# Opening loads of a cross-attention layer: two weights and two biases issued by ScalarE, context rows first on SP, a semaphore more

## The chip, the core and the metric

The program runs on one core of one Trainium2 chip. The metric is the device time of that core in microseconds for one execution of the whole program. One program holds the whole layer: every input is loaded once, everything between lies in the core's own memories (SBUF, and eight banks of PSUM for what TensorE writes), and the result is stored once. The engines (TensorE, VectorE, ScalarE, GpSimd) and SyncE, which here only issues transfers, each work through a list of instructions in its written order and meet by semaphores. A transfer is issued by SyncE (SP's queue) or by ScalarE (its own queue) and adds 16 to a semaphore when all of it has landed.

## The reference

A gated layer: cross-attention of 2048 query rows to 1601 context rows (256 columns each), then a feed-forward part in which each row picks two of eight experts. Everything is in float32. Cut to what matters:

```python
x = x + tanh(g_xattn) * xattn(layernorm(x), ctx_1024)
x = x + tanh(g_ffn) * ffn(layernorm(x))

def xattn(x, c):
    q, k, v = x @ Wq.T + bq, c @ Wk.T + bk, c @ Wv.T + bv
    attn = softmax(q @ k.T / 16)
    return (x + attn @ v) @ Wo.T + bo

def ffn(x):                       # E = 8 experts, K = 2, R = 64
    gates, idx = top_k(x @ Wg.T + bg, 2)
    h = gelu(einsum('nd,erd->enr', x, W1))
    out = 2.0 * einsum('enr,edr->ned', h, W2)
    return sum over the two chosen experts of softmax(gates) * out
```

## The kernel before

Rows lie on the 128 partitions. The 1601 context rows make 12 full tiles of 128 rows and a rest of 65; the 2048 query rows make 16 tiles, which the attention takes in 8 groups of two. To multiply in float32 at TensorE's faster rate the kernel splits each operand in a high part (a rounded copy, written by ScalarE) and a low part (the rest, written by VectorE) and adds three products (the helper `three`, lines 467 to 471).

The kernel never makes queries and keys apart. It multiplies Wk and Wq first (`wkq`, line 499), so that the keys' side is one projection of the context (`KQ`), and the scores are the normalized x times `KQ`. The same is done for Wv and Wo. After that come the scores, the softmax and the weighing, group by group, and then the feed-forward part, tile by tile. From the key projection on, TensorE goes from one matmul to the next.

The edit lies in the opening. Each engine has its own written order there.

- **SyncE** issues the loads, one behind the other, without a wait: the first four context tiles `ctx_nat` in two loads of two tiles (line 334, both count on the semaphore `ctx0`), `wk` and `wq` (lines 335 and 336, both on `wkq`), four more context tiles (`ctx1`, line 337), the last four and the rest of 65 rows (`ctx2`, lines 338 and 339), `wo`, `wv`, the short vectors bv and bo, the first half of x (`x0`), the two gates, the second half of x, and what the router needs.
- **ScalarE** issues two loads ahead of its table load: bq, as a column of `wq` (line 869, semaphore `bq`), and bk (line 870). Both are short vectors laid out over the partitions, element by element, so each is 256 packets of 4 bytes. Then it copies the transposed context (`ctxT_hi`, `ctx_high`, line 875) out of PSUM, and the product of the weights (`wkq_hi`, line 881).
- **TensorE** runs seven warm-up matmuls on a tile of ones (line 490; a float32 matmul is two instructions), transposes two context tiles per `transpose_ctx` (line 483, four transposes each), twice, then the product of Wk and Wq (line 499), then the other five `transpose_ctx`, then the small products with bk (line 510), a transpose (line 516), and the key projection (lines 469 to 471). Its waits there are these:

```python
piece, count_of = ((("ctx0", 32),) * 2 + (("ctx1", 16),) * 2 + (("ctx2", 32),) * 3)[g]
pe.wait_ge(ld[piece], count_of)
...
pe.wait_ge(ld["wkq"], 32)
pe.wait_ge(ld["bq"], 16)
```

So both of the first two `transpose_ctx` wait for all four tiles, and the product waits for Wk, Wq and bq.

- **VectorE** writes the tile of ones, waits for bq and spreads it (`bq_wide`, line 1127), and then makes the low parts (`ctxT_lo`, line 1132; `wkq_lo`, line 1140) in the order of ScalarE's copies. The fifth and sixth `transpose_ctx` reuse the PSUM banks of the first two and wait for those low parts.

Of the kernel before, what the change touches and what calls it, by code (L numbers as in the profile page):

```python
# [31 lines left out]
P = 128  # L32
# [4 lines left out]
def flamingo_layer(nc, x, ctx_1024, g_xattn, g_ffn, Wq, bq, Wk, bk, Wv, bv, Wo, bo, Wg, bg, W1, W2, out):  # L37
    SQ, D = x.shape[1], x.shape[2]
# [25 lines left out]
    with ExitStack() as ctx:  # L64
        def sb(name, shape, dt=F32):
            return ctx.enter_context(nc.sbuf_tensor(name, shape, dt))
# [4 lines left out]
        def sem(name):  # L71
            return ctx.enter_context(nc.semaphore(name))


        X = sb("X", [P, TILES * D])
        ident = sb("ident", [P, P])
        warm = sb("warm", [P, P])
        ctx_nat = sb("ctx_nat", [P, KT, D])
# [4 lines left out]
        wq = sb("wq", [P, DC, D + 1])  # L83
        w_kv = sb("w_kv", [P, 2, DC, D])
        w_out = sb("w_out", [P, 2, DC, D])
        wk, wv = w_kv[:, 0], w_kv[:, 1]
        wo, woT = w_out[:, 0], w_out[:, 1]
# [21 lines left out]
        gates = sb("gates", [P, 2])  # L109
# [43 lines left out]
        def reuse(w):  # L153
# [24 lines left out]
        B = bank("B")  # L178


        ld = {n: sem("ld_" + n) for n in ("wkq", "bq", "bk", "ctx0", "ctx1", "ctx2", "wo", "wv", "bvo", "gates",
                                          "x0", "x1", "w1", "w2", "wg")}
        s_ident0 = sem("ident_zero"); s_ident = sem("ident_ready")
        s_const = sem("constants_ready")
# [57 lines left out]
        def key_rows(n):  # L242
            return P if n < FULL else REST
# [37 lines left out]
        def ctx_bank(g):  # L281
            return (*S, S[0], S[1], B)[g]
# [37 lines left out]
        x_rows = x[0].rearrange("(p t) d -> p (t d)", t=TILES)  # L320
        out_rows = out[0].rearrange("(p t) d -> p (t d)", t=TILES)

        def column(v):
            return v.rearrange("(a p) -> p a", p=P)

        def row(v):
            return v.rearrange("(a d) -> a d", a=1)

        @block.sync
        def _(sp):  # L330
            full = ctx_1024[0, 0:FULL * P, :].rearrange("(p n) d -> p n d", n=FULL)
            third = FULL // 3
            for n in range(0, third, 2):
                sp.dma_start(ctx_nat[:, n:n + 2, :], full[:, n:n + 2, :]).then_inc(ld["ctx0"], 16)
            sp.dma_start(wk, Wk.rearrange("(a p) d -> p a d", p=P)).then_inc(ld["wkq"], 16)
            sp.dma_start(wq[:, :, 0:D], Wq.rearrange("(a p) d -> p a d", p=P)).then_inc(ld["wkq"], 16)
            sp.dma_start(ctx_nat[:, third:2 * third, :], full[:, third:2 * third, :]).then_inc(ld["ctx1"], 16)
            sp.dma_start(ctx_nat[:, 2 * third:FULL, :], full[:, 2 * third:FULL, :]).then_inc(ld["ctx2"], 16)
            sp.dma_start(ctx_nat[0:REST, FULL, :], ctx_1024[0, FULL * P:KEYS, :]).then_inc(ld["ctx2"], 16)
            sp.dma_start(wo, Wo.rearrange("(a p) d -> p a d", p=P)).then_inc(ld["wo"], 16)  # L340
            sp.dma_start(wv, Wv.rearrange("(a p) d -> p a d", p=P)).then_inc(ld["wv"], 16)
            n = TILES // 2 * D
            with nc.allow_non_contiguous_dma(reason="short vectors"):
                sp.dma_start(bv_col[:], column(bv)).then_inc(ld["bvo"], 16)
                sp.dma_start(bo_row[:], row(bo)).then_inc(ld["bvo"], 16)
                sp.dma_start(X[:, 0:n], x_rows[:, 0:n]).then_inc(ld["x0"], 16)
                for i, g in enumerate((g_xattn, g_ffn)):
                    sp.dma_start(gates[:, i:i + 1], row(g).to_broadcast([P, 1])).then_inc(ld["gates"], 16)
                sp.dma_start(X[:, n:2 * n], x_rows[:, n:2 * n]).then_inc(ld["x1"], 16)
                sp.dma_start(wg[:], Wg).then_inc(ld["wg"], 16)  # L350
                sp.dma_start(bg_wide[:], row(bg).to_broadcast([P, E])).then_inc(ld["wg"], 16)
            sp.wait_ge(s_wvo_mm, 1)
            sp.dma_start(w1, W1.rearrange("e r d -> (e r) d").rearrange("(a p) d -> p a d", p=P)
                         ).then_inc(ld["w1"], 16)
            sp.wait_ge(s_vb_mm, 1)
            for dc in range(DC):
                sp.dma_start(w2[:, dc, :, :], W2[:, dc * P:(dc + 1) * P, :].rearrange("e p r -> p e r")
                             ).then_inc(ld["w2"], 16)

            for t in range(0, TILES - 2, 2):  # L360
                sp.wait_ge(s_final, t + 2)
                sp.dma_start(out_rows[:, t * D:(t + 2) * D], X[:, t * D:(t + 2) * D]).then_inc(s_out, 16)
            for t in range(TILES - 2, TILES):
                sp.wait_ge(s_final, t + 1)
                sp.dma_start(out_rows[:, t * D:(t + 1) * D], X[:, t * D:(t + 1) * D]).then_inc(s_out, 16)
            sp.wait_ge(s_out, 16 * (TILES // 2 + 1))
# [99 lines left out]
        def _(pe):  # L466
# [5 lines left out]

            def transpose_ctx(g):

                piece, count_of = ((("ctx0", 32),) * 2 + (("ctx1", 16),) * 2 + (("ctx2", 32),) * 3)[g]
                pe.wait_ge(ld[piece], count_of)
                if g in (4, 5):
                    pe.wait_ge(s_cT_lo, g - 3)
                for jc in range(DC):
                    for n in [n for n in (2 * g, 2 * g + 1) if n < KT]:  # L480
                        k = key_rows(n)
                        at = jc * 2 * P + (n - 2 * g) * P
                        mm = pe.transpose(ctx_bank(g)[:, at:at + k], ctx_nat[0:k, n, jc * P:(jc + 1) * P],  # L483
                                          ident[0:k, 0:k])
                mm.then_inc(s_cT, 1)
# [3 lines left out]
            for _ in range(WARM_UP):  # L489
                pe.matmul(A[0][:, 0:P], warm[:], warm[:], start=True, stop=True)  # L490
            pe.wait_ge(s_ident, 1)
            transpose_ctx(0)
            transpose_ctx(1)

            pe.wait_ge(ld["wkq"], 32)
# [6 lines left out]
            for g in range(2, 7):  # L502
                transpose_ctx(g)
# [361 lines left out]

        @block.scalar
        def _(act):
            with nc.allow_non_contiguous_dma(reason="short vectors"):
                act.dma_start(wq[:, :, D], column(bq)).then_inc(ld["bq"], 16)
                act.dma_start(bk_col[:], column(bk)).then_inc(ld["bk"], 16)  # L870
# [160 lines left out]
            g = GROUPS - 1  # L1031
# [468 lines left out]
```

## Time and profile before

| | us |
|---|---|
| median of 3 runs | 273.07 |
| lowest and highest of them | 272.9 and 273.97 |
| the profiled execution's own time | 274.29 |
| its span, first to last instruction | 272.5 |
| TensorE busy in the span | 262.9 (96%) |
| VectorE busy | 201.9 (74%) |
| ScalarE busy | 164.9 (61%) |
| GpSimd busy | 112.8 (41%) |

The profile is one execution; times in it count from the span's first instruction. A row of a timeline gives the start, the duration, the engine (a q behind its name: the engine's sequencer, which issues a transfer), the source line, the operation, what it writes and what it reads, the shapes and how many instructions the row merges; in brackets stands how long the engine had been idle and what ended that. The chain of waits is followed back from the last instruction, at each step to what released it. Matmuls are pipelined, so the end of one overlaps the next; the distance from start to start is what one costs.

### The profile page before, as it was taken

The numbers are of one execution on the slowest core, as the hardware profiler recorded it, in microseconds if no ns is written. First come the engines' busy times: TensorE is split into PE (matmuls) and PEld (weight loads), VectorE is DVE, ScalarE is ACT, GpSimd is POOL, SyncE is SP. The second block draws the span as 40 slices with busy tenths as digits, with TensorE's granted clock in tenths as the row PEclk, the third lists the DMA queues.
The fourth block names the chain that finished last, engine by engine and source line by source line (L and its number), as shares of the span: only waits on it lengthen the run. The fifth ranks groups of instructions, "written<-read, shape, count | busy, mean of one in ns | idle before, by whom it ended". The sixth has DMA issues, their size and how long they took to land.

```text
span 272.5 us, 5772 instructions
## 1 busy us (share of the span) xinstructions
PE 262.9 (96%) x2112; PEld 257.4 (94%) x2112; DVE 201.9 (74%) x503; ACT 164.9 (61%) x380; POOL 112.8 (41%) x146
## 2 busy tenths in 40 slices
PE   6999989989999999999999999999989999999995
PEld 6898989988999999999999999999979999999994
DVE  0699687888877788688688677777677397777784
ACT  2555744997584775776667665666485354555540
POOL 2013420465266177167257345337577153222221
PEclk9999999999999999999999999999999999999999
DMA  6930500000000000000000000000000001111112
GB/s 184 384 140 9 146 4 0 2 0 1 2 0 2 0 2 2 2 0 2 0 2 0 0 2 1 2 0 2 1 0 2 0 2 38 43 38 41 38 40 81
DMA packets 7228, 8.32 MB, mean 31 GB/s; under 512 B 3670, under 2 KB 5536, under 8 KB 6944
## 3 DMA queue, kind: packets, MB, share of 16 engines
q1 hardware_dynamic: 6656, 7.95, 8.6%
q8 instruction: 17, 0.28, 0.5%
q14 instruction: 11, 0.09, 0.1%
q10 hardware_dynamic: 544, 0.00, 0.1%
HBM read 5.85 MB, written 2.10 MB: 29 GB/s over the span
## 4 chain that ended last, share of the span: by engine, by line
PE 86%; DVE 6%; ACT 4%; DMA 2%; issue 1%; SPq 0%; ACTq 0%
PE S L469 13%; PE S L471 12%; PE S L470 12%; PE A L469 11%; PE A L471 11%; PE A L470 11%; DVE max_parts L1211 4%; DMA ctx_nat<-in_ctx 2%; ACT sT_odd L933 1%; PE S L483 1%; PE T L706 1%; PE B L737 1%; PE A L737 1%; DVE max_part L1219 1%; PE T L469 1%
## 5 line engine op out<-in xcount | busy, mean ns | idle before, releaser
L469 PE MATMUL A<-VO_hi,pT_hi 128*128 128x258 f32 (+1 forms) x208 | 60.2, 289 | 0.5 <-DVE X L1256 0.5
L469 PE MATMUL S<-xnT_hi,KQ_hi 128*128 128x256 f32 (+1 forms) x208 | 59.3, 285 | 0.5 <-DVE w1T_lo L1271 0.5
L471 PE MATMUL A<-VO_hi,pT_lo 128*128 128x258 f32 (+1 forms) x208 | 58.8, 282 | 0.0
L470 PE MATMUL A<-VO_lo,pT_hi 128*128 128x258 f32 (+1 forms) x208 | 58.7, 282 | 0.0
L471 PE MATMUL S<-xnT_hi,KQ_lo 128*128 128x256 f32 (+1 forms) x208 | 58.5, 281 | 0.0
L470 PE MATMUL S<-xnT_lo,KQ_hi 128*128 128x256 f32 (+1 forms) x208 | 58.3, 280 | 0.0
L411 POOL TENSOR_TENSOR pT_lo<-ctx_nat,pT_hi 128x512 fp32r<-128x512 f32 (+1 forms) x28 | 33.8, 1215 | 47.2 <-ACT pT_hi L947 47.2
L411 POOL TENSOR_TENSOR pT_lo<-sT_odd,pT_hi 128x512 fp32r<-128x512 f32 (+1 forms) x28 | 33.9, 1215 | 37.5 <-ACT pT_hi L947 37.5
L469 PEld LDWEIGHTS A<-VO_hi,pT_hi 128*128 128x128 f32 (+1 forms) x208 | 39.2, 189 | 0.7 <-issue 0.7
L470 PEld LDWEIGHTS A<-VO_lo,pT_hi 128*128 128x128 f32 (+1 forms) x208 | 39.5, 190 | 0.0
L469 PEld LDWEIGHTS S<-xnT_hi,KQ_hi 128*128 128x128 f32 (+1 forms) x208 | 38.3, 184 | 1.2 <-DVE w1T_lo L1271 0.7
L471 PEld LDWEIGHTS A<-VO_hi,pT_lo 128*128 128x128 f32 (+1 forms) x208 | 39.3, 189 | 0.0
L470 PEld LDWEIGHTS S<-xnT_lo,KQ_hi 128*128 128x128 f32 (+1 forms) x208 | 38.5, 185 | 0.0
L471 PEld LDWEIGHTS S<-xnT_hi,KQ_lo 128*128 128x128 f32 (+1 forms) x208 | 38.3, 184 | 0.0
L1211 DVE TENSOR_REDUCE max_parts<-sT_odd 128x256 f32<-128x1024 f32 (+1 forms) x12 | 26.4, 2200 | 11.9 <-ACT sT_odd L933 11.9
L1211 DVE TENSOR_REDUCE max_parts<-ctx_nat 128x256 f32<-128x1024 f32 (+1 forms) x12 | 26.2, 2187 | 11.0 <-ACT ctx_nat L933 11.0
L933 ACT ACTIVATE ctx_nat<-S,key_bias 128x256 f32<-128x256 f32 (+1 forms) x52 | 21.8, 470 | 16.6 <-PE S L471 16.4
L933 ACT ACTIVATE sT_odd<-S,key_bias 128x256 f32<-128x256 f32 (+1 forms) x52 | 22.1, 476 | 15.4 <-PE S L471 15.2
L448 POOL TENSOR_TENSOR ctx_nat<-ctx_nat,expert_gate 128x512 f32<-128x512 f32 x14 | 14.6, 1045 | 33.3 <-DVE expert_gate L1399 33.3
L947 ACT ACTIVATE pT_hi<-sT_odd 128x512 fp32r<-128x512 f32 (+1 forms) x28 | 16.6, 598 | 7.0 <-PE A L471 6.9
L469 PE MATMUL S<-w1T_hi,ctxT_hi 128*128 128x260 f32 x64 | 18.6, 290 | 1.3 <-issue 1.3
L947 ACT ACTIVATE pT_hi<-ctx_nat 128x512 fp32r<-128x512 f32 (+1 forms) x28 | 16.8, 605 | 4.8 <-PE A L471 4.7
(207 smaller groups left out, 658.5 us busy)
## 6 DMA issues: line engine op xcount, KB each, us to landing
X<-in_x SPq DMA_DIRECT2D x2, 1024.0 KB, 8.3
out<-X SPq DMA_DIRECT2D x7, 256.0 KB, 2.0
ctx_nat<-in_ctx SPq DMA_DIRECT2D x2, 512.0 KB, 5.8
ctx_nat<-in_ctx SPq DMA_DIRECT2D x2, 256.0 KB, 3.8
w_kv<-in_L_ffn_W SPq DMA_DIRECT2D x1, 512.0 KB, 3.8
w_out<-in_L_ffn_W SPq DMA_DIRECT2D x2, 256.0 KB, 4.3
w_kv<-in_L_xattn_Wk SPq DMA_DIRECT2D x1, 256.0 KB, 4.7
wq<-in_L_xattn_Wq SPq DMA_DIRECT2D x1, 256.0 KB, 5.0
```

What stands on the lines that cost most here:

```text
L411: pool.tensor_tensor(piece_part(pT_lo, i), piece_part(sT[g % 2], i), f32(piece_part(pT_hi, i)), ALU.subtract).then_inc(s_pT_lo, 1)
L448: pool.tensor_tensor(hid[:, par], hid[:, par], expert_gate[:, par, :].unsqueeze(2).to_broadcast([P, E, R]), ALU.mult).then_inc(s_gated, 1)
L469: pe.matmul(dst, lhs_hi, rhs_hi, start=first, stop=False)
L470: pe.matmul(dst, lhs_hi, rhs_lo, start=False, stop=False)
L471: return pe.matmul(dst, lhs_lo, rhs_hi, start=False, stop=last)
L483: mm = pe.transpose(ctx_bank(g)[:, at:at + k], ctx_nat[0:k, n, jc * P:(jc + 1) * P], ident[0:k, 0:k])
L706: mm = pe.transpose(z_bank(t)[:, dc * P:(dc + 1) * P], zb[:, par, dc * P:(dc + 1) * P], ident[:])
L737: mm = pe.transpose(hidden_bank(t)[:, et * P:(et + 1) * P], flat[:, et * P:(et + 1) * P], ident[:])
L933: act.activation(sT[g % 2][0:k, n, :], S[slot(g, i) % 4][0:k, j * Q:(j + 1) * Q], ACT.Identity, bias=key_bias[0:k, n:n + 1]).then_inc(s_co ...
L947: act.activation(piece_part(pT_hi, i), piece_part(sT[g % 2], i), ACT.Copy).then_inc(s_pT_hi, 1)
L1211: dve.reduce_max(max_parts[:, s, :], sT[g % 2][:, n0:n1, :].rearrange("p n q -> p q n"), AX_X).then_inc(s_set, 1)
L1219: dve.reduce_max(max_part[:], max_parts[:].rearrange("p s q -> p q s"), AX_X).then_inc(s_fold, 1)
```

## The change

Three edits in the opening, nothing else. SyncE no longer issues Wk and Wq; ScalarE issues them, ahead of bq and bk. The second of the two loads of the first four context tiles counts on a semaphore of its own, `ctx0b`, and the first `transpose_ctx` waits for the first load alone, the second for the second. On SyncE's list the two gates now stand ahead of the first half of x.

```diff
-            for n in range(0, third, 2):
-                sp.dma_start(ctx_nat[:, n:n + 2, :], full[:, n:n + 2, :]).then_inc(ld["ctx0"], 16)
-            sp.dma_start(wk, Wk.rearrange("(a p) d -> p a d", p=P)).then_inc(ld["wkq"], 16)
-            sp.dma_start(wq[:, :, 0:D], Wq.rearrange("(a p) d -> p a d", p=P)).then_inc(ld["wkq"], 16)
+            sp.dma_start(ctx_nat[:, 0:2, :], full[:, 0:2, :]).then_inc(ld["ctx0"], 16)
+            sp.dma_start(ctx_nat[:, 2:third, :], full[:, 2:third, :]).then_inc(ld["ctx0b"], 16)
...
-                sp.dma_start(X[:, 0:n], x_rows[:, 0:n]).then_inc(ld["x0"], 16)
                 for i, g in enumerate((g_xattn, g_ffn)):
                     sp.dma_start(gates[:, i:i + 1], row(g).to_broadcast([P, 1])).then_inc(ld["gates"], 16)
+                sp.dma_start(X[:, 0:n], x_rows[:, 0:n]).then_inc(ld["x0"], 16)
...
-                piece, count_of = ((("ctx0", 32),) * 2 + (("ctx1", 16),) * 2 + (("ctx2", 32),) * 3)[g]
+                piece, count_of = ((("ctx0", 16), ("ctx0b", 16)) + (("ctx1", 16),) * 2 + (("ctx2", 32),) * 3)[g]
...
         def _(act):
+            act.dma_start(wk, Wk.rearrange("(a p) d -> p a d", p=P)).then_inc(ld["wkq"], 16)
+            act.dma_start(wq[:, :, 0:D], Wq.rearrange("(a p) d -> p a d", p=P)).then_inc(ld["wkq"], 16)
             with nc.allow_non_contiguous_dma(reason="short vectors"):
                 act.dma_start(wq[:, :, D], column(bq)).then_inc(ld["bq"], 16)
```

SyncE's list from its start to the first half of x, before (`w_kv` holds Wk and Wv, `w_out` holds Wo; `wq` is Wq with the column for bq):

```order
L334 DMA ctx_nat<-in_ctx 128x512 x2
L335 DMA w_kv<-in_L_xattn_Wk 128x2x256
L336 DMA wq<-in_L_xattn_Wq 128x2x256
L337 DMA ctx_nat<-in_ctx 128x1024
L338 DMA ctx_nat<-in_ctx 128x1024
L339 DMA ctx_nat<-in_ctx 65x256
L340 DMA w_out<-in_L_xattn_Wo 128x2x256
L341 DMA w_kv<-in_L_xattn_Wv 128x2x256
L344 DMA bv_col<-in_L_xattn_bv 128x2x1
L345 DMA bo_row<-in_L_xattn_bo 1x256
L346 DMA X<-in_x 128x2048
```

The same stretch now:

```order
L333 DMA ctx_nat<-in_ctx 128x512
L334 DMA ctx_nat<-in_ctx 128x512
L335 DMA ctx_nat<-in_ctx 128x1024
L336 DMA ctx_nat<-in_ctx 128x1024
L337 DMA ctx_nat<-in_ctx 65x256
L338 DMA w_out<-in_L_xattn_Wo 128x2x256
L339 DMA w_kv<-in_L_xattn_Wv 128x2x256
L342 DMA bv_col<-in_L_xattn_bv 128x2x1
L343 DMA bo_row<-in_L_xattn_bo 1x256
L345 DMA gates<-in_g_xattn 128x1
L345 DMA gates<-in_g_ffn 128x1
L346 DMA X<-in_x 128x2048
```

Wk and Wq have gone, every context load has moved up by two places behind the first two, and the gates have come ahead of x.

ScalarE's list from its start to the first copies out of PSUM, before:

```order
L869 DMA wq<-in_L_xattn_bq 128x2x1
L870 DMA bk_col<-in_L_xattn_bk 128x2x1
L871 ACT_TABLE_LOAD
L875 ACTIVATE ctxT_hi<-S 128x2x256 x2
L881 ACTIVATE wkq_hi<-T 128x256
```

And now:

```order
L866 DMA w_kv<-in_L_xattn_Wk 128x2x256
L867 DMA wq<-in_L_xattn_Wq 128x2x256
L869 DMA wq<-in_L_xattn_bq 128x2x1
L870 DMA bk_col<-in_L_xattn_bk 128x2x1
L871 ACT_TABLE_LOAD
L875 ACTIVATE ctxT_hi<-S 128x2x256 x2
L881 ACTIVATE wkq_hi<-T 128x256
```

The two biases and the table load now stand behind the two weights. TensorE's and VectorE's lists are the same as before but for the second `transpose_ctx`, which waits for `ctx0b`.

## Rows read from the trace of the kernel before

**Rows 1.** The page: busy time per engine, and granted clock in 40 slices.

```profile
PE 262.9 (96%) x2112; PEld 257.4 (94%) x2112; DVE 201.9 (74%) x503; ACT 164.9 (61%) x380; POOL 112.8 (41%) x146
...
PEclk9999999999999999999999999999999999999999
```

**Rows 2.** Chain of waits, opening: start us, us, what held the chain.

```profile
1.17 4.13 DMA ctx_nat<-in_ctx
...
14.20 0.19 PE S L469
...
23.86 1.73 PE A L571 x8
```

**Rows 3.** Timeline of TensorE, first 12 us.

```profile
1.04 3.35 PE L490 MATMUL A<-warm 128*128 128x128 f32 x14 [1.04 <-DVE warm L1123]
5.43 1.94 PE L483 MATMUL S<-ident,ctx_nat 128*128 128x128 f32 x8 [1.04 <-DMA ctx_nat<-in_ctx]
7.19 2.08 PE L499 MATMUL T<-wq,w_kv 128*128 128x257 f32 x4
9.06 1.71 PE L499 MATMUL A<-wq,w_kv 128*128 128x257 f32 x4
10.61 1.91 PE L483 MATMUL S<-ident,ctx_nat 128*128 128x128 f32 x16
```

**Rows 4.** Busy time by stretch; the last three columns: granted clock, DMA share, GB/s.

```profile
6.00:8.00 2.00, 2.00 (x9) 1.69 (x8) 0.69 (x1) 1.20 (x2) 0.00 (x0) 1.00 1.04 415
```

**Rows 5.** Transfers from 0 to 5.5 us: GB/s in 40 slices, ScalarE's queue.

```profile
GB/s 0 0 0 0 0 0 0 0 0 0 0 0 15 149 164 134 104 149 283 358 196 90 120 61 105 30 90 105 224 238 298 313 270 232 203 143 180 313 343 417
...
q10 hardware_dynamic: 544, 0.00, 5.4%
```

**Rows 6.** Line 334, the two loads of the first four context tiles.

```profile
DMA to landing us min/median/max: 3.4/3.8/4.1
```

**Rows 7.** Timeline of SyncE's issues.

```profile
0.72 0.87 SPq L334 DMA_DIRECT2D ctx_nat<-in_ctx  x2
...
2.11 0.47 SPq L336 DMA_DIRECT2D wq<-in_L_xattn_Wq  x1
2.62 0.47 SPq L337 DMA_DIRECT2D ctx_nat<-in_ctx  x1
...
4.43 0.57 SPq L340 DMA_DIRECT2D w_out<-in_L_xattn_Wo  x1
...
6.49 0.35 SPq L346 DMA_DIRECT2D X<-in_x  x1
```

**Rows 8.** Transfers by line: count, KB each, median us from issue to landing.

```profile
X<-in_x SPq DMA_DIRECT2D x2, 1024.0 KB, 8.3
...
ctx_nat<-in_ctx SPq DMA_DIRECT2D x2, 512.0 KB, 5.8
...
wq<-in_L_xattn_Wq SPq DMA_DIRECT2D x1, 256.0 KB, 5.0
w_out<-in_L_xattn_Wo SPq DMA_DIRECT2D x1, 256.0 KB, 6.3
...
wq<-in_L_xattn_bq ACTq DMA_DIRECT2D x1, 1.0 KB, 3.6
```

**Rows 9.** Timeline of ScalarE, first 2 us.

```profile
0.72 0.46 ACTq L869 DMA_DIRECT2D wq<-in_L_xattn_bq  x1
...
1.73 1.28 ACT L871 ACT_TABLE_LOAD   x1 [1.73 <-issue]
```

**Rows 10.** Timeline of VectorE: copy of bq, low parts, first read of x.

```profile
4.30 0.29 DVE L1127 COPY bq_wide<-wq 128x256 f32<-128x256 f32 x1 [3.30 <-DMA wq<-in_L_xattn_bq]
...
9.80 0.42 DVE L1140 TENSOR_TENSOR wkq_lo<-T,wkq_hi 128x256 fp32r<-128x256 f32 x1
...
11.88 2.48 DVE L1132 TENSOR_TENSOR ctxT_lo<-S,ctxT_hi 128x512 fp32r<-128x512 f32 x4 [0.16 <-ACT ctxT_hi L875]
...
18.39 0.75 DVE L1169 BATCH_NORM_STATS2 x_bn<-X 128x6 f32<-128x256 f32 x2
```

More of the change, by code:

```diff
@@ L178, in flamingo_layer @@
         B = bank("B")
-        ld = {n: sem("ld_" + n) for n in ("wkq", "bq", "bk", "ctx0", "ctx1", "ctx2", "wo", "wv", "bvo", "gates",
+        ld = {n: sem("ld_" + n) for n in ("wkq", "bq", "bk", "ctx0", "ctx0b", "ctx1", "ctx2", "wo", "wv", "bvo", "gates",
                                           "x0", "x1", "w1", "w2", "wg")}
```

## The prediction

> **What bounds the kernel now.** I read the page's busy table first, then the chain of waits, then the first 14 us in the timeline of each engine. TensorE is busy for 96% of the span [rows 1], and the edit touches nothing behind the loads, so it can only move the point from which TensorE runs without a stop. The chain of waits shows where that is: it goes back to a load of context rows, 4.13 us from its issue at 1.17, and from then on it stays on TensorE [rows 2]. In TensorE's own timeline the warm-up runs from 1.04 for 3.35 us, until 4.39; the transposes of the first four context tiles start at 5.43, so there is a hole of 1.04 us; then the transposes, the product of Wk and Wq (7.19 to 10.61, 3.42 us), and the transposes of the other tiles follow without a break [rows 3]. The first matmul of the key projection ends the chain's opening part at 14.20 [rows 2].
>
> The second thing to see there is the clock. The granted clock reads full through the whole span [rows 1], yet eight transposes take 1.94 us and sixteen of the same shape take 1.91 us [rows 3]: the first ones ran at 1.2 GHz, the later ones at 2.4. The product runs at the low level nearly to its end: its first half takes 1.87 us from start to start (7.19 to 9.06), its second 1.55. At the high level eight matmuls of 256 columns take 1.73 us [rows 2]; that is what the product (eight of 257) would cost there, 1.69 us less than 3.42. Before the clock rose, TensorE had worked without a break since 5.43; the warm-up alone, with the hole behind it, had not brought it.
>
> Third, the transfers. In the first 5.5 us they stand far below what they later reach: 415 GB/s between 6 and 8 us [rows 4], but in the slices from 2.9 to 3.85 us (0.1375 us each) about 86 GB/s [rows 5]. In that time ScalarE's queue, q10, moves its 544 packets of bq and bk, which hold almost no bytes. Against 415 GB/s the trough loses 0.96 x (1 - 86/415) = 0.76 us.
>
> **The change, part by part.** I take the sum against the profiled execution and carry the difference over to the median of the runs: that execution took 274.29 us with a span of 272.5, the median is 273.07.
>
> First tiles: four transposes now wait for the first 256 KB alone. Today the two pieces land 3.4 and 4.1 us after their issues at 0.72 and 1.17 [rows 2, 6, 7], so at about 4.1 and 5.30. If the first still lands by 4.39, the transposes follow the warm-up at once and TensorE's hole of 1.04 us closes there. Each four cost 0.97 us at the low level, so the second four run from 5.36 to 6.33, and their piece lands about then (5.30 today, with Wk now beside it). Neither part is a gain by itself: what TensorE wins here it can keep only if the product's operands are there at 6.33.
>
> The product waits for Wk, Wq and bq. Today Wq, issued at 2.11 and landed 5.0 us later, is there at 7.1 and sets the start at 7.19; bq landed long before, at 4.3 (issue 0.72 + 3.6) [rows 3, 7 to 9]. Now bq stands behind Wk and Wq on ScalarE's queue. The bytes ahead of Wq (first four tiles, Wk, Wq) are the same 1,024 KB, so Wq lands at 7.1 if nothing else changes and at 7.1 - 0.76 = 6.35 if the trough goes away, because bq and bk no longer come first. Behind Wq, bq may have to let the next context rows pass (512 KB on SP's queue, landed today at 2.62 + 5.8 = 8.4 [rows 7, 8]): then 8.4, or 7.65 without the trough. So bq lies between 6.35 and 8.4. I take 7.2: the trough mostly gone, bq half behind those rows. The product then starts where it does today, change 0.0 us, with bounds of -0.85 and +1.2.
>
> The Trainium skill, page "DMA: Bandwidth & Descriptors", section "Queues, rings and completion order", says that each DMA engine takes turns between the queues a packet at a time. By whole loads in turn bq would come behind the context rows, at 7.65 without the trough, and the sum would be 0.45 us worse; by small turns it would come at 6.35. No row here has two queues with large loads at once.
>
> The clock: TensorE now works without a break from 1.04 to 6.33, warm-up and transposes in one. That the clock is at the high level when the product begins, and that a pause of under 1 us ahead of it does not take that back, is my choice; the rows show only the rise after work without a break. The product then costs 1.73 us in place of 3.42: -1.69 us. Bounds: 0 (the clock stays low through the product) and -2.2 (the second four transposes run fast as well, 0.97 to 0.48).
>
> The rest of the context: the transposes of the ninth context tile on would start at 7.2 + 1.73 + 0.44 = 9.37 (0.44 being a quarter of the sixteen at the high level, which end 1.75 us later than they start; 11.05 today) and wait for all rows. Today Wo, next in SP's queue, lands at 4.43 + 6.3 = 10.7 [rows 7, 8]; less its own 256 KB at 415 GB/s [rows 4], 0.63 us, the last context rows are there at about 10.1, and at 9.3 without the trough. I take 9.5: +0.15 us, bounds 0 and +0.75.
>
> Hidden parts. Two more issues on ScalarE (SP's of the same loads lie 0.51 us apart, from 2.11 to 2.62 [rows 7]) move its table load from 1.73 by 1.0 us; it takes 1.28 us and would end at 4.0 [rows 9], while the first eviction has nothing to read before the first four transposes end at 5.36: cover 1.3 us. VectorE has the copy of bq at the head of its queue, today at 4.30; at 7.2 it holds up the low parts of the first two context groups. With 0.3 for the copy, five groups at 0.62 each (four take 2.48) and about 1.2 for the two pieces of the weight product (0.42 each, with a short copy ahead of each) VectorE would have the fifth group at about 11.8, and the key projection wants it at about 12.6 (14.20 - 1.54) [rows 2, 10]: cover 0.8 us, and beyond that each us is paid in full. X's first half goes behind two gate loads but SP has two loads fewer ahead of it, so it is issued at 6.5 as before, lands by about 14.8 (8.3 later) [rows 7, 8], and is first read at 18.39 [rows 10], now 16.9: cover 2.1 us.
>
> Sum: 0.0 - 1.69 + 0.15 = -1.54 us. The profiled execution would take 272.75 us, and the median 273.07 - 1.54 = **271.5 us**.
>
> **Rivals.** *Everything in time.* bq lands by 6.35, nothing pauses, and the clock is high: product start -0.85, product -1.69. The ninth tile's transposes are then wanted at 8.5. If the last rows come at 9.3, they set the gain, 11.05 - 9.3 = 1.75: 271.3 us; if the slices around the trough, mostly 100 to 300 GB/s [rows 5], fill up too and the rows are there by 8.5, it is 2.54: 270.5. Taken as 270.9. For it: the trough has q10's small packets in it. Against: large loads now share the engines from the start.
>
> *The wait moves to bq.* bq lets the second 512 KB of context pass and lands at 8.4; the clock is high. Product start +1.2, product -1.69: 272.6 us. For it: SP's context issue now comes two issues earlier, so that load is queued before bq. Against: the trough.
>
> *Only the issue moved.* The order of bytes decides, the loads land as today, and the clock is still low during the product: 273.07, no change. For it: one queue alone fills the engines, 415 GB/s [rows 4]. The Trainium skill, the same page, section "Rules for kernel authors", says that spreading loads over issuing engines brings no bandwidth and saves only issue time. The rows from 6 to 8 us agree with it.
>
> *Slower: late and at the low clock.* bq lands at 8.4, TensorE pauses 2 us after the second transposes, and its clock is low when the product starts and stays so beyond it. Product start +1.2, the product as today, and 1.5 us of transposes behind it at the low level in place of 0.75 at the high: +1.95, 275.0 us. It decides from a landing of bq at 7.8 on, where +0.6 and +0.75 make 1.37. For it: today the pause of 1.04 us behind the warm-up was followed by 5 us at the low level [rows 3]. Against: the pause now comes behind 5.3 us of work, not 3.35.
>
> **How the numbers follow.** Forecast 0.43, everything in time 0.12, wait moves to bq 0.16, only the issue moved 0.17, late and low 0.12. A measurement of this kernel can tell 0.5%, 1.37 us, from no change. The forecast lies just beyond that bound, so I give 0.37 of its 0.43 to faster and 0.06 to the same; with everything in time faster is 0.49. The two cases near 273 give 0.33 to the same, 0.39 with the rest, and the last gives slower 0.12. The range reaches from the early end of everything in time, 270.4, to 274.0, halfway between no change and late and low; outside lies most of the slow case.
>
> **What would show it.** Right: the first transpose within 0.1 us of the warm-up's end; the product starting near 7.2 and taking under 2 us to the next transposes; the first key projection near 12.5. Wrong: a first transpose at 5 or later (Wk slows the first rows); TensorE waiting for bq beyond 8; the product still over 3 us; a wait of more than 0.7 us for the last context rows; VectorE's low part of the context, behind the copy of bq, ending the wait of the key projection.

## The result and the profile after

The changed kernel takes 277.74 us (median of 4 runs, 277.46 to 278.08) beside 273.52 us for the kernel before (median of 4, 272.9 to 274.08). The ratio is 1.0152, with a 95% interval of 1.013 to 1.0174: slower by 1.5%, where 0.6% faster was forecast. The profiled execution took 278.08 us, its span is 276.3; the one before, 274.29 and 272.5. Both differ by 3.8 us; the medians differ by 4.2, as two of the four runs before lie near 273.

The timeline of TensorE after, which answers to [rows 3] (start, duration, line, operation, count; idle time ahead and what ended it):

```profile
1.04 3.35 PE L488 MATMUL A<-warm 128*128 128x128 f32 x14 [1.04 <-DVE warm L1123]
4.44 0.92 PE L481 MATMUL S<-ident,ctx_nat 128*128 128x128 f32 x4
5.67 0.66 PE L481 MATMUL S<-ident,ctx_nat 128*128 128x128 f32 x4 [0.31 <-DMA ctx_nat<-in_ctx]
9.77 2.05 PE L497 MATMUL T<-wq,w_kv 128*128 128x257 f32 x4 [3.44 <-DMA wq<-in_L_xattn_bq]
11.62 1.92 PE L497 MATMUL A<-wq,w_kv 128*128 128x257 f32 x4
13.33 2.88 PE L481 MATMUL S<-ident,ctx_nat 128*128 128x128 f32 x16
...
17.65 0.43 PE L467 MATMUL S<-ctxT_hi,wkq_hi 128*128 128x402 f32 x1
```

The hole behind the warm-up is gone: the first transposes start at 4.44 in place of 5.43. But behind the second four TensorE stands still for 3.44 us, and the row names who ended that: bq. The product starts at 9.77 (7.19 before), takes 3.56 us from start to start (3.42), and the key projection's first matmul comes 4.32 us behind the product's end. The matching start before is 13.96, 3.35 us behind 10.61 [rows 3], read from the same timeline:

```profile
13.96 0.43 PE L469 MATMUL S<-ctxT_hi,wkq_hi 128*128 128x402 f32 x1
```

So the opening ends 3.69 us later, and that is nearly the whole difference of the spans: 2.58 from the product's start, 0.14 from the product, 0.97 from the transposes behind it.

The chain of waits of the opening now begins on ScalarE's queue and runs through bq (compare [rows 2]); the issues to landing answer to [rows 8]:

```profile
1.73 7.91 DMA wq<-in_L_xattn_bq
9.77 2.05 PE T L497 x4
```

```profile
ctx_nat<-in_ctx SPq DMA_DIRECT2D x2, 512.0 KB, 6.1
...
wq<-in_L_xattn_Wq ACTq DMA_DIRECT2D x1, 256.0 KB, 5.2
...
wq<-in_L_xattn_bq ACTq DMA_DIRECT2D x1, 1.0 KB, 7.9
```

Wq, issued at 1.21, is there at 6.4, sooner than the 7.1 before. bq, 1 KB, is issued at 1.73 and there at 9.64. The packets of the two queues between 6 and 8 us show in which company (count, MB, share of the 16 engines):

```profile
q1 hardware_dynamic: 190, 0.71, 93.4%
q10 hardware_dynamic: 196, 0.00, 5.6%
```

q1 is SP's queue, nearly all of it 4 KB packets of context rows, q10 ScalarE's with the 4-byte packets of bq and bk: in these two microseconds as many of the small as of the large.

The stretches of 1 us show the clock (the third column from the right is the granted clock):

```profile
7.00:8.00 1.00, 0.00 (x0) 0.00 (x0) 0.00 (x0) 0.00 (x0) 0.00 (x0) 1.00 0.95 332
8.00:9.00 1.00, 0.00 (x0) 0.00 (x0) 0.00 (x0) 0.00 (x0) 0.00 (x0) 0.74 1.05 332
9.00:10.00 1.00, 0.23 (x1) 0.26 (x2) 0.34 (x2) 0.00 (x0) 0.00 (x0) 0.50 1.11 320
...
14.00:15.00 1.00, 1.00 (x6) 1.00 (x5) 0.48 (x2) 0.57 (x1) 0.00 (x0) 0.50 1.01 426
15.00:16.00 1.00, 1.00 (x10) 1.00 (x9) 0.78 (x2) 0.74 (x3) 0.00 (x0) 0.85 0.99 418
```

The second four transposes (0.66 us where the first four took 0.92) already ran at the higher level, so the clock had risen near 5 us. In the pause it falls to half, between 8 and 9, stays there through the product, and comes back between 15 and 16.

### The profile page after: what moved, and what is told of

The parts are those of the page before. It is cut to its first block, busy times and chain, and to the rows that moved or that the text cites. A ratio compares the mean times of both kernels' runs of the same rounds, so it can differ in the third digit from the quotient of the medians.

```text
span 276.3 us, 5772 instructions
## 1 busy us (share of the span) xinstructions
PE 263.9 (96%) x2112; PEld 258.1 (93%) x2112; DVE 201.8 (73%) x503; ACT 165.1 (60%) x380; POOL 112.8 (41%) x146
## 4 chain that ended last, share of the span: by engine, by line
PE 85%; DVE 6%; ACT 4%; DMA 3%; issue 1%; ACTq 0%
PE S L467 12%; PE S L469 12%; PE S L468 12%; PE A L467 11%; PE A L469 11%; PE A L468 11%; DVE max_parts L1211 4%; DMA wq<-in_L_xattn_bq 3%; ACT sT_odd L933 1%; PE T L704 1%; PE B L735 1%; PE A L735 1%; DVE max_part L1219 1%; PE T L467 1%; PE T L468 1%
## 5 line engine op out<-in xcount | busy, mean ns | idle before, releaser
L933 ACT ACTIVATE sT_odd<-S,key_bias 128x256 f32<-128x256 f32 (+1 forms) x52 | 22.1, 475 | 15.4 <-PE S L469 15.2
```

The source lines that it names most:

```text
L933: act.activation(sT[g % 2][0:k, n, :], S[slot(g, i) % 4][0:k, j * Q:(j + 1) * Q], ACT.Identity, bias=key_bias[0:k, n:n + 1]).then_inc(s_co ...
```

## The experiments

The theory after this: bq lands late because its small packets share the DMA engines, in turns, with large packets of SP's queue; the pause that this makes costs the clock too. The rivals: a load lands when the bytes queued ahead of it have moved, whatever the packets; a load of single elements takes 8 us wherever it stands; the clock plays no part.

### The biases ahead of the weights again

```diff
-            act.dma_start(wk, Wk.rearrange("(a p) d -> p a d", p=P)).then_inc(ld["wkq"], 16)
-            act.dma_start(wq[:, :, 0:D], Wq.rearrange("(a p) d -> p a d", p=P)).then_inc(ld["wkq"], 16)
             with nc.allow_non_contiguous_dma(reason="short vectors"):
                 act.dma_start(wq[:, :, D], column(bq)).then_inc(ld["bq"], 16)
                 act.dma_start(bk_col[:], column(bk)).then_inc(ld["bk"], 16)
+            act.dma_start(wk, Wk.rearrange("(a p) d -> p a d", p=P)).then_inc(ld["wkq"], 16)
+            act.dma_start(wq[:, :, 0:D], Wq.rearrange("(a p) d -> p a d", p=P)).then_inc(ld["wkq"], 16)
```

> The changed kernel with one thing undone: bq and bk go ahead of Wk and Wq on ScalarE's queue again. Theory of turns (each DMA engine gives ScalarE's queue and SP's queue one packet in turn, so a 4-byte packet or a 1 KB packet waits for a 2 or 4 KB one of context rows each time): bq lands near 4.3 us as in the kernel before, but Wk and Wq now wait behind 512 small packets and take their own turns against 4 KB packets; Wq lands at 8.5 to 9.5 us, the product starts there, the clock has fallen or is low, and the time is 275.5 to 277.5 us. Rival, bytes ahead (a load lands when the bytes queued ahead of it have moved, whatever the packets): Wq lands by 7.2 us, the product starts there at the high clock, 271.5 to 272.5 us.

Measured: 278.91 us, ratio 1.019 (1.0158 to 1.0222). bq lands 3.5 us after its issue, bk 4.4; now the weights are late. Issues to landing of this kernel, and TensorE's row:

```profile
w_kv<-in_L_xattn_Wk ACTq DMA_DIRECT2D x1, 256.0 KB, 8.0
wq<-in_L_xattn_Wq ACTq DMA_DIRECT2D x1, 256.0 KB, 8.9
```

```profile
11.22 2.08 PE L497 MATMUL T<-wq,w_kv 128*128 128x257 f32 x4 [5.11 <-DMA wq<-in_L_xattn_Wq]
```

The product starts at 11.22, against 7.2 or less by the rival and 8.5 to 9.5 by the theory, and the time lies above the theory's 275.5 to 277.5. "Bytes ahead" has fallen; the direction of the theory holds, but its time for Wq was too short, and why is not shown. The order of the four loads on ScalarE's queue is not the whole fault: in both orders the load that TensorE needs and that stands behind the others there is late.

### Context rows in packets of 1 KB

```diff
-            sp.dma_start(ctx_nat[:, third:2 * third, :], full[:, third:2 * third, :]).then_inc(ld["ctx1"], 16)
-            sp.dma_start(ctx_nat[:, 2 * third:FULL, :], full[:, 2 * third:FULL, :]).then_inc(ld["ctx2"], 16)
+            for n in range(third, FULL):
+                sp.dma_start(ctx_nat[:, n:n + 1, :], full[:, n:n + 1, :]).then_inc(ld["ctx1" if n < 2 * third else "ctx2"], 16)
...
-                piece, count_of = ((("ctx0", 16), ("ctx0b", 16)) + (("ctx1", 16),) * 2 + (("ctx2", 32),) * 3)[g]
+                piece, count_of = ((("ctx0", 16), ("ctx0b", 16)) + (("ctx1", 64),) * 2 + (("ctx2", 80),) * 3)[g]
```

> The changed kernel with the third to sixth pair of context tiles loaded tile by tile, so that SP's packets there are 1 KB and not 4 KB; the bytes and their order stay. Theory of turns (bq's 4-byte packets go about one to one with SP's packets, 196 to 190 between 6 and 8 us in the changed kernel): a turn now takes a quarter of the time, bq lands at 6.5 to 7.3 us instead of 9.6, the product starts there at the high clock, 272.8 to 273.6 us. Rival, bq waits until the bytes queued ahead of it have moved, or is slow by itself: bq at 9.0 to 9.7 us, 277 to 278 us.

Measured: 274.56 us (ratio 1.0019, 0.9998 to 1.0039, beside 274.08). The same bytes in the same order, in smaller packets, and bq comes 2.3 us sooner: 5.6 us after its issue in place of 7.9. TensorE's rows and the clock:

```profile
5.04 0.66 PE L481 MATMUL S<-ident,ctx_nat 128*128 128x128 f32 x4 [0.36 <-DMA ctx_nat<-in_ctx]
7.43 2.05 PE L497 MATMUL T<-wq,w_kv 128*128 128x257 f32 x4 [1.74 <-DMA wq<-in_L_xattn_bq]
...
10.88 1.91 PE L481 MATMUL S<-ident,ctx_nat 128*128 128x128 f32 x16
```

```profile
7.00:8.00 1.00, 0.57 (x2) 0.51 (x3) 0.68 (x2) 0.00 (x0) 0.00 (x0) 0.68 1.11 363
8.00:9.00 1.00, 1.00 (x4) 0.82 (x3) 0.81 (x2) 0.00 (x0) 0.00 (x0) 0.50 1.09 369
```

bq landed at 7.3, at the end of the expected range. The size of the packets is not all that changed, though: SyncE took 3.75 us to issue the eight loads of 128 KB, and the transfers fell to 218 GB/s from 5 to 6 us and 157 from 6 to 7, so bq also had less beside it. The changed kernel's own trace tells the two apart. From 8 to 9.5 us SP's queue was as busy as from 6 to 8, but with mostly 1 KB packets (count, MB, share of the 16 engines):

```profile
q1 hardware_dynamic: 435, 0.49, 94.7%
q10 hardware_dynamic: 335, 0.00, 12.9%
```

ScalarE's small packets went at 98 per us beside packets of 4 KB, and at 223 per us beside packets of mostly 1 KB. So the size of the packets beside them sets the pace of bq's; how much of the 2.3 us came from the thinner issue is not shown.

The time missed the expected 272.8 to 273.6, and the rows say why: in a pause of 1.74 us the clock fell as well, between 7 and 8, and the product took 3.45 us (7.43 to 10.88).

### TensorE kept busy while it waits

```diff
+            for _ in range(15):
+                pe.matmul(A[0][:, 0:P], warm[:], warm[:], start=True, stop=True)
             pe.wait_ge(ld["wkq"], 32)
             pe.wait_ge(ld["bq"], 16)
```

> The changed kernel with 15 more warm-up matmuls (on the tile of ones, result unused) between the first eight transposes and the wait for Wk, Wq and bq, so that TensorE has no pause of 3.4 us there. It parts the price of bq's late landing from that of the clock. Theory (bq late costs 2.6 us of start, the pause and the clock that falls in it cost the rest): bq lands at 9.6 us as in the changed kernel, the product starts at 9.8 us and takes 1.7 us, the key projection starts near 14.9 us, and the time is 274.2 to 274.7 us. Rival, the clock does not fall because of the pause: the product takes 3.4 us all the same and the time stays at 277.7 us.

Measured: 275.31 us (ratio 1.0071, 1.0042 to 1.01), 0.6 above the upper end expected and 2.4 below the changed kernel. The steps came as expected; the range did not fit them, as the changed kernel's profiled 278.08 less the 2.76 us below makes 275.3.

```profile
6.34 3.51 PE L494 MATMUL A<-warm 128*128 128x128 f32 x30
9.73 1.11 PE L499 MATMUL T<-wq,w_kv 128*128 128x257 f32 x4
10.68 1.03 PE L499 MATMUL A<-wq,w_kv 128*128 128x257 f32 x4
11.54 1.91 PE L481 MATMUL S<-ident,ctx_nat 128*128 128x128 f32 x16
...
14.89 0.43 PE L467 MATMUL S<-ctxT_hi,wkq_hi 128*128 128x402 f32 x1
```

bq is as late as in the changed kernel, 7.9 us after its issue, and the product starts as late, at 9.73, but takes 1.81 us, and the key projection starts at 14.89 (expected: near 14.9) in place of 17.65. Of what the changed kernel loses, the pause's effect on the clock is thus 2.76 us in the trace. What is left is bq's.

### bq on SP's queue, behind the second pair of tiles

```diff
             sp.dma_start(ctx_nat[:, 2:third, :], full[:, 2:third, :]).then_inc(ld["ctx0b"], 16)
+            with nc.allow_non_contiguous_dma(reason="short vectors"):
+                sp.dma_start(wq[:, :, D], column(bq)).then_inc(ld["bq"], 16)
...
-                act.dma_start(wq[:, :, D], column(bq)).then_inc(ld["bq"], 16)
```

> The changed kernel with bq alone moved from ScalarE's queue to SP's, behind the load of the third and fourth context tile; Wk, Wq and bk stay on ScalarE's queue. Theory of turns: in SP's own queue bq's packets follow one another, so bq lands by 6 us; Wq lands near 6.4 us, the product starts there at the high clock, and the last context rows (9.8 us as in the changed kernel) set the rest: 271.8 to 272.6 us. Rival, short loads of single elements take 8 us from their issue wherever they stand: bq near 9.5 us and 277.7 us.

Measured: 272.97 us, ratio 0.9986 (0.9965 to 1.0006): no difference from the kernel before that can be told, and above the expected 271.8 to 272.6. bq lands 5.2 us after its issue in place of 7.9, at 6.8 (by 6 was expected), so a load of single elements does not take 8 us wherever it stands. TensorE waits 0.42 us for it, the product is fast, and then the last context rows are late:

```profile
6.97 1.11 PE L499 MATMUL T<-wq,w_kv 128*128 128x257 f32 x4 [0.42 <-DMA wq<-in_L_xattn_bq]
7.92 1.03 PE L499 MATMUL A<-wq,w_kv 128*128 128x257 f32 x4
8.79 1.04 PE L483 MATMUL S<-ident,ctx_nat 128*128 128x128 f32 x8
10.16 1.09 PE L483 MATMUL S<-ident,ctx_nat 128*128 128x128 f32 x8 [0.34 <-DMA ctx_nat<-in_ctx]
```

### The semaphore alone

The kernel before with `ctx0` and `ctx0b` apart, and every load where it was.

```diff
-            for n in range(0, third, 2):
-                sp.dma_start(ctx_nat[:, n:n + 2, :], full[:, n:n + 2, :]).then_inc(ld["ctx0"], 16)
+            sp.dma_start(ctx_nat[:, 0:2, :], full[:, 0:2, :]).then_inc(ld["ctx0"], 16)
+            sp.dma_start(ctx_nat[:, 2:third, :], full[:, 2:third, :]).then_inc(ld["ctx0b"], 16)
...
-                piece, count_of = ((("ctx0", 32),) * 2 + (("ctx1", 16),) * 2 + (("ctx2", 32),) * 3)[g]
+                piece, count_of = ((("ctx0", 16), ("ctx0b", 16)) + (("ctx1", 16),) * 2 + (("ctx2", 32),) * 3)[g]
```

> The kernel before with the semaphore alone: loads, queues and their order as before, the first two context tiles on ctx0, the next two on ctx0b. Theory (the semaphore closes TensorE's hole behind the warm-up, the clock rises near 5 us and a pause of under 1 us ahead of the product does not bring it down): first transposes at 4.4 us, product at 7.2 us and 1.7 us long, key projection 1.5 to 1.8 us sooner than before, 271.7 to 272.1 us beside 273.5. Rival, the pause of 0.9 us costs the clock: product 3.4 us long, no change, 273.5 us.

Measured: 273.05 us beside 273.69, ratio 0.9991 (0.9972 to 1.0011): no difference that can be told, where 271.7 to 272.1 was expected. In the trace the theory holds in part:

```profile
5.42 1.04 PE L483 MATMUL S<-ident,ctx_nat 128*128 128x128 f32 x4 [0.18 <-DMA ctx_nat<-in_ctx]
7.00 1.14 PE L499 MATMUL T<-wq,w_kv 128*128 128x257 f32 x4 [0.54 <-DMA wq<-in_L_xattn_Wq]
7.98 1.03 PE L499 MATMUL A<-wq,w_kv 128*128 128x257 f32 x4
8.85 1.04 PE L483 MATMUL S<-ident,ctx_nat 128*128 128x128 f32 x8
10.09 1.09 PE L483 MATMUL S<-ident,ctx_nat 128*128 128x128 f32 x8 [0.20 <-DMA ctx_nat<-in_ctx]
...
12.62 0.43 PE L469 MATMUL S<-ctxT_hi,wkq_hi 128*128 128x402 f32 x1
```

The product takes 1.85 us, and the key projection starts 1.34 us before its place in [rows 3]'s execution, where 1.5 to 1.8 was expected: the last context rows now hold TensorE up, by 0.20 us. The clock rose later than expected, as the second four transposes still took 1.04 us, the low level; so the pause of 0.54 us behind them says nothing about a clock that was already high. The profiled execution took 272.91 us, 1.38 less than the 274.29 of the one before. But 274.29 is no middle of the kernel before: its runs lie between 272.8 and 274.5 in this comparison. The fastest of them are as fast as this kernel.

### A longer warm-up, nothing else

```diff
-    WARM_UP = 7
+    WARM_UP = 9
```

> The kernel before with nine warm-up matmuls instead of seven, so that TensorE is busy until 5.2 us and has hardly a hole ahead of the first transposes; loads, queues and semaphores as before. Theory (what the semaphore of its own gives is the clock and nothing else, since the product waits for Wq either way): the clock rises near 5 to 6 us, the product starts at 7.0 to 7.3 us and takes 1.7 to 1.9 us, 272.8 to 273.2 us. Rival (the early transposes themselves are the gain): product at the low clock as before, 273.7 us.

Measured: 273.15 us (272.98 to 273.28) beside 274.08 (273.05 to 274.66), ratio 0.997 (0.9956 to 0.9983).

```profile
1.04 3.83 PE L490 MATMUL A<-warm 128*128 128x128 f32 x18 [1.04 <-DVE warm L1123]
5.55 1.06 PE L483 MATMUL S<-ident,ctx_nat 128*128 128x128 f32 x8 [0.69 <-DMA ctx_nat<-in_ctx]
7.01 1.14 PE L499 MATMUL T<-wq,w_kv 128*128 128x257 f32 x4 [0.39 <-DMA wq<-in_L_xattn_Wq]
...
12.65 0.43 PE L469 MATMUL S<-ctxT_hi,wkq_hi 128*128 128x402 f32 x1
```

The eighteen warm-up instructions took 3.83 us where fourteen had taken 3.35, so the clock rose within them. The transposes still wait for all four tiles (5.55) and the key projection starts at 12.65, with the semaphore alone at 12.62. What the semaphore gives in the trace, then, is the clock. This is the only version tried whose gain the comparison can tell, and its runs lie within 0.3 us of each other, where those of the kernel before lie within 1.6: the spread of the kernel before is what a product at the low clock in some of its runs would give. That each single run follows its clock so is not shown, since only one execution of each is profiled.

### bq sooner, and the small products in the wait

bq on SP's queue between the two loads of the first four tiles, and the products with bk (line 510 before) ahead of the last three context transposes.

```diff
             sp.dma_start(ctx_nat[:, 0:2, :], full[:, 0:2, :]).then_inc(ld["ctx0"], 16)
+            with nc.allow_non_contiguous_dma(reason="short vectors"):
+                sp.dma_start(wq[:, :, D], column(bq)).then_inc(ld["bq"], 16)
             sp.dma_start(ctx_nat[:, 2:third, :], full[:, 2:third, :]).then_inc(ld["ctx0b"], 16)
...
-            for g in range(2, 7):
-                transpose_ctx(g)
-
+            transpose_ctx(2)
+            transpose_ctx(3)
             pe.wait_ge(ld["bk"], 16)
...
             mm.then_inc(s_small_mm, 1)
+
+            for g in range(4, 7):
+                transpose_ctx(g)
...
-                act.dma_start(wq[:, :, D], column(bq)).then_inc(ld["bq"], 16)
```

> The changed kernel with bq on SP's queue between the two loads of the first four context tiles, and TensorE's small products with bk ahead of the last three context transposes instead of behind them. Theory: bq lands near 5 us, the product starts with Wq at 6.4 us at the high clock, the small products (1.3 us) fill the wait for the last context rows, and the key projection starts at 12.0 to 12.4 us: 272.2 to 272.8 us. Rival (the last context rows, at 10.1 us, and the copies behind them set the start whatever stands ahead): 272.9 to 273.1 us.

Measured: 275.07 us, ratio 1.0027 (1.0007 to 1.0047), neither expected outcome.

```profile
6.68 1.12 PE L483 MATMUL S<-ident,ctx_nat 128*128 128x128 f32 x4 [1.44 <-DMA ctx_nat<-in_ctx]
7.59 1.92 PE L499 MATMUL T<-wq,w_kv 128*128 128x257 f32 x4
...
14.66 0.42 PE L469 MATMUL S<-ctxT_hi,wkq_hi 128*128 128x402 f32 x1 [0.72 <-DVE ctxT_lo L1135]
```

bq landed near 5 us, as expected, but the load that stands behind it on its queue was now late: 1.44 us of waiting for the second pair of tiles. The first half of the product (7.59 to 9.31) ran at the low level. And with the small products ahead, VectorE's low parts came too late for the key projection, 0.72 us: the cover that the prediction gave that path was used up.

### x ahead of the gates, and the changed kernel once more

```diff
+                sp.dma_start(X[:, 0:n], x_rows[:, 0:n]).then_inc(ld["x0"], 16)
                 for i, g in enumerate((g_xattn, g_ffn)):
                     sp.dma_start(gates[:, i:i + 1], ...).then_inc(ld["gates"], 16)
-                sp.dma_start(X[:, 0:n], x_rows[:, 0:n]).then_inc(ld["x0"], 16)
```

> The changed kernel with the first half of x ahead of the two gates on SP's list again, as in the kernel before. Theory (x is read long after it lands): x lands at 13.5 to 14.5 us instead of 16.2, nothing waits for it either way, and the time stays at 277.4 to 278.1 us. Rival (the gates hold x up and it is late): 1 us or more faster.

Measured: 276.82 us in 2 runs, ratio 1.0101 (1.0071 to 1.0132), 0.9 below the changed kernel in its own comparison, where 277.4 to 278.1 was expected. In its trace the product starts at 9.61, waiting for bq as well, and the clock is back sooner. The clock had also risen late: TensorE's rows show no break from 1.04 to 6.12, and yet the eight transposes took 1.93 us, as at the low level.

```profile
4.19 1.93 PE L481 MATMUL S<-ident,ctx_nat 128*128 128x128 f32 x8
```

Both kernels were therefore run side by side.

> The changed kernel once more, beside the run with x ahead of the gates on the same chip, because that run came out 0.9 us below the changed kernel though nothing waits for x. Theory A (the 0.9 us is where the clock happens to come back: 12.7 us there, 15.3 us here): the two kernels overlap, each somewhere between 276.5 and 278.2 us, medians within 0.5 us. Theory B (the order of gates and x costs 0.9 us): 277.7 us here and 276.8 us there, without overlap.

> The changed kernel with x ahead of the gates on SP's list, once more, beside the changed kernel. Theory A (the difference is where the clock comes back): overlaps the changed kernel, median within 0.5 us of it. Theory B (the order costs 0.9 us): 276.8 us, without overlap.

Measured: the changed kernel 277.36 us (276.71 to 278.13; ratio 1.0133, 1.0094 to 1.0172), with x ahead of the gates 277.52 (276.82 to 277.68; ratio 1.0139, 1.0102 to 1.0176). They overlap: the order of gates and x costs nothing here that can be told. The trace of the repeated changed kernel has the same long wait for bq, which landed 8.3 us after its issue, but its first tiles came later, and TensorE waited 0.68 us for them:

```profile
5.07 0.63 PE L481 MATMUL S<-ident,ctx_nat 128*128 128x128 f32 x4 [0.68 <-DMA ctx_nat<-in_ctx]
...
10.18 2.05 PE L497 MATMUL T<-wq,w_kv 128*128 128x257 f32 x4 [3.21 <-DMA wq<-in_L_xattn_bq]
```

## Why the prediction was wrong

In the prediction's own terms: the product's start was put at 0.0 us and measured +2.58, the clock's -1.69 measured +0.14 for the product and +0.97 behind it, and the +0.15 for the last context rows measured nothing, as they were there in time. Point by point, by its own steps.

- **First tiles: right.** The first 256 KB were there in time and the transposes followed the warm-up (4.44; "within 0.1 us of the warm-up's end"). The second pair came 0.31 us late. It does not hold in every execution: in the repeat the first transpose started at 5.07, behind a wait for its tiles, which the prediction had named as a sign of being wrong.
- **Wk and Wq: right.** Without the trough Wq was to land at 6.35; it landed at 6.4, when 1.4 MB had moved in all, as at 7.1 before. One reading behind it was wrong: of q10's 544 packets only 163 moved between 2.9 and 3.85 us in the kernel before, not all.
- **bq: the step that failed.** It was put between 6.35 and 8.4, at 7.2, on the ground that it might have to let one load of 512 KB pass; small turns were taken to cost nothing. It landed at 9.64. What was mis-sized is the cost of the turns: not a load against a load, but packets against packets. bq is 256 packets on 16 engines, 16 on each; each of the two 512 KB loads is 8 packets of 4 KB on each, 0.16 us apiece at 415 GB/s. If each packet of bq lets one of these pass, 16 turns take 2.5 us from Wq's landing at 6.4 on, to 8.9. That is an estimate, and 0.7 us short of the measured landing; how the rest comes about is not shown. What the runs do show is that beside 4 KB packets the small ones went at 98 per us and beside mostly 1 KB ones at 223, and that bq landed 2.3 us sooner with smaller packets, more thinly issued, beside it. The Trainium skill, page "DMA: Bandwidth & Descriptors", section "Queues, rings and completion order", has the rule on turns a packet at a time that the prediction drew on. The trace agrees in that the two queues gave about equal numbers, 196 to 190 between 6 and 8 us; how many packets go in one turn these counts do not show. It is no fixed exchange, as the trace of the kernel before shows between 4.4 and 5 us, with 2 KB and 1 KB packets on SP's queue:

```profile
q1 hardware_dynamic: 91, 0.12, 77.6%
q10 hardware_dynamic: 234, 0.00, 21.7%
```

- **The clock: the rise came in time, the pause was not the forecast's.** In this execution the clock rose before the product would have begun (near 5 us). That was not sure: in the kernel with x ahead of the gates it was still low for all eight transposes, over the same unbroken work. Pauses of 0.69 and 0.39 us did not bring a high clock down (the longer warm-up). But here the pause was 3.44 us instead of 0.87, and the clock fell in it. The product took 3.56 us, not 1.73. TensorE kept busy over the same wait gave 1.81.
- **The last context rows.** 9.5 was taken, 10.1 was the bound. Where the product was early (semaphore alone, bq on SP) they held TensorE until 10.09 and 10.16: the bound was the value, and it limited what these two kernels gained.
- **Hidden parts: covered in this run.** ScalarE's table load starts at 2.77 and its first eviction at 5.40. VectorE copies bq at 9.66, and the key projection still starts right behind TensorE's own work. The first half of x landed at 16.2, not 14.8, with the gates ahead of it, and was first read at 22.1. Only the kernel that moved the small products ahead used that cover up.
- **The base.** The working took 1.69 us out of the profiled execution, in which the product ran at the low clock, and carried it to the median. The longer warm-up, whose trace has the product at the high clock and the same loads, moves the median by 0.9 us. So even with bq in time the term would have been about half of what was counted, as an estimate from that one comparison.
- **The rival that came true** is "late and at the low clock", with a chance of 0.12. Its formula was the later start of the product, the product as before, and transposes at the low level behind it. With bq at 9.64 in place of 8.4 that is what was read: 2.58, 0.14 and 0.97. The rival "only the issue moved" fell: the same bytes, but the last load of the shorter queue was passed by two others. "The wait moves to bq" had the place and half the price, since it kept the clock high.

With both queues full the transfers ran at 332 GB/s from 7 to 9 us, no more than one queue alone had moved (415 GB/s from 6 to 8 us [rows 4]). The Trainium skill's rule that spreading loads over issuing engines brings no bandwidth (page "DMA: Bandwidth & Descriptors", section "Rules for kernel authors") agrees with that. What the move changed was who waits for whom.

## What to carry to other kernels

Moving large loads to the queue that holds a short load of single elements puts the short one last in two ways, behind them and in turns with the other queue. Putting the short loads first again was no cure: then Wq was late instead (278.91 us), and with bq between two loads on SP's queue the one behind it was. No version that moved loads between the queues was faster than the kernel before by anything that the comparison can tell. A wait can cost TensorE twice, when its clock falls in it: price a later start with the matmuls behind it at the low level, and fill a hole in the warm-up before reordering loads. And take the base of a forecast from the spread of the runs: the profiled execution before was one of the longer ones, and the term that was to be saved was probably not in all of them.

## What was not expected of the hardware

The granted clock reads full from 6 to 8 us in the kernel before [rows 4], where the product's matmuls run at the low level; in the changed kernel the column agreed with the spacing of the matmuls from its first fall on (0.50 from 9 us). Until then the distance of matmuls from start to start is the better reading.

In a pause of 1.74 us ahead of the product the clock fell (packets of 1 KB); in pauses of 0.69 and 0.39 us it did not (longer warm-up). Its rise moves between executions: the first four transposes, right behind the same warm-up, took 0.60 us with the packets of 1 KB and 1.06 with the semaphore alone.

While the gates, two loads of one value to 128 partitions, were in flight with x behind them, SP's queue moved few bytes: 62 GB/s from 10 to 11 us and 50 from 11 to 12 in the changed kernel, against 365 and 410 in the kernel with x ahead of them. It cost nothing here, as x is read much later. That the gates alone make it is not shown: in the kernel before, with the gates between the two halves of x, no microsecond from 6 to 16 fell below 320 GB/s.

```profile
10.00:11.00 1.00, 1.00 (x3) 0.81 (x4) 1.00 (x2) 0.00 (x0) 0.00 (x0) 0.50 0.37 62
```

```profile
10.00:11.00 1.00, 1.00 (x3) 0.75 (x3) 0.99 (x2) 0.00 (x0) 0.00 (x0) 0.50 1.26 365
```
